# A fused attention and feed-forward block: narrower roots in the first stage, the shift, the turns and the skip parts moved

### Which function is being tuned?

```python
# x: (4, 384, 64, 64); _ln_c normalises over the 384 channels
def conv(x):                                  # x is _ln_c(input)
    x_attn, x_skip = x[:, :96], x[:, 96:]
    xn = layer_norm(x_attn) * ln_w + ln_b     # over the 96 channels
    qkv = bn(w_qkv @ xn)                      # 16 + 16 + 96
    attn = softmax(q.T @ k * 16 ** -0.5)      # 4096 x 4096 in each image
    xm = relu(concat([v @ attn.T, x_skip]))
    return bn(w_proj @ xm)                    # inv = g / sqrt(v + eps); y * inv + (b - m * inv)

x = x + conv(_ln_c(x))
t = to_tokens(x)
t = t + gelu(_ln_t(t) @ kron(c_fc_1, c_fc_2).T) @ kron(c_proj_1, c_proj_2).T
```

### What was edited?

Each chunk of the first stage now takes a root of four columns, the attention norm's alone; the input norm's variances are kept for all chunks and their root for the core's four groups is taken in one instruction of sixteen columns, behind the last low part of v. The last two chunks have a root each instead of one joint root. The two loads of the second batch norm have a semaphore of their own, and its root comes before the first stage's chunk 6. In the first stage a chunk's turn stands between the two pairs of the chunk before's maxima, and the QKV products stand elsewhere among them. The shift of the second batch norm is formed right behind the rows of segment 1, no longer in unit (2, 13), and the transfers that add it to groups 0 to 2 are issued in units (1, 5), (2, 5) and (3, 5). In group 0 the skip part stands in units 10 to 13 in place of 8, 9, 11 and 12, and in every group the first half is kept, and its factor taken, one unit later.

```diff
-KEEP_AT = 1
+KEEP_AT = 2
...
-SKIP_RELU_AT, SKIP_HIGH_AT = ((8, 9, 11, 12), (1, 4, 7, 10)), (13, 12)
-LOW_SKIP_AT = 13
-SHIFT_RESIDUAL_AT = {(3, 1): 0, (3, 5): 1, (3, 11): 2}
-N_QKV_LOADS, N_SCALE_LOADS, N_LOADS = 4, 4, 14
-TOPS_ROW_AT, BOUNDS_AT = (0, 13), (0, 14)
+SKIP_RELU_AT, SKIP_HIGH_AT = ((10, 11, 12, 13), (1, 4, 7, 10)), (14, 12)
+LOW_SKIP_AT = (15, 13)
+SHIFT_RESIDUAL_AT = {(1, 5): 0, (2, 5): 1, (3, 5): 2}
+N_QKV_LOADS, N_SCALE_LOADS, N_LOADS = 4, 2, 12
+TOPS_ROW_AT, BOUNDS_AT = (0, 14), (0, 15)
...
-WP_SCALED_AT, WP_HIGH_AT, WP_LOW_AT, SHIFT_AT = (1, 10), (1, 13), (2, 10), (2, 13)
+WP_SCALED_AT, WP_HIGH_AT, WP_LOW_AT = (1, 10), (1, 13), (2, 10)
...
# TensorE, phase_a
-                for j in range(EARLY_CHUNKS):
-                    turn_stacks(j)
-                    qkv_products(j + 2)
-                    first_maxima(j, 0, TPC)
+                turn_stacks(0)
+                qkv_products(2)
+                first_maxima(0, 0, 2)
+                turn_stacks(1)
+                first_maxima(0, 2, 2)
+                qkv_products(3)
+                first_maxima(1, 0, 2)
+                turn_stacks(2)
+                first_maxima(1, 2, 2)
+                qkv_products(4)
+                first_maxima(2, 0, 2)
+                turn_stacks(3)
+                first_maxima(2, 2, 2)
+                first_maxima(3, 0, TPC)
+                qkv_products(5)
 
                 turn_stacks(4)
                 qkv_products(6)
...
                 early_values(0)
+                early_values(1)
                 first_maxima(4, 0, 2)
-                early_values(1)
                 early_values(2)
+                early_values(3)
                 turn_stacks(5)
-                early_values(3)
+                early_values(4)
                 qkv_products(7)
+                early_values(5)
                 first_maxima(4, 2, 2)
-                early_values(4)
+                early_values(6)
                 first_maxima(5, 0, 2)
-                early_values(5)
-                early_values(6)
                 early_values(7)
...
# ScalarE
                     last = act.activation(vq[:, s, t, 0:QKV], ps[:, j % 2, t * QKV:(t + 1) * QKV], ACT.Copy,
-                                          scale=rstd[:, j, 1, t:t + 1])
+                                          scale=rstd[:, j, t:t + 1])
...
-                if i == HALF:
+                if i == HALF + 1:
                     half_factor(g)
...
             early_exponentials(2)
+            early_exponentials(3)
             stack_k(5)
-            early_exponentials(3)
+            early_exponentials(4)
             copy_stacks(5)
-            early_exponentials(4)
             early_exponentials(5)
+            early_exponentials(6)
             scale_qkv(6)
-            early_exponentials(6)
+            early_exponentials(7)
             scale_qkv(7)
-            early_exponentials(7)
+            early_exponentials(8)
             stack_k(6)
-            early_exponentials(8)
+            early_exponentials(9)
...
# VectorE
+            def set_up_shift():
+
+                v.wait_ge(w_loaded, 16 * (N_LOADS - N_SCALE_LOADS))
+                v.tensor_tensor(bn_mean, bn_mean, binv_row[:, :], ALU.mult).then_inc(mean_scaled, 1)
+                v.wait_ge(mean_scaled, 1)
+                v.tensor_tensor(shift_row[:, :], shift_row[:, :], bn_mean, ALU.subtract).then_inc(shift_step, 1)
...
-                if at == SHIFT_AT:
-                    v.tensor_tensor(bn_mean, bn_mean, binv_row[:, :], ALU.mult).then_inc(mean_scaled, 1)
-                    v.wait_ge(mean_scaled, 1)
-                    v.tensor_tensor(shift_row[:, :], shift_row[:, :], bn_mean, ALU.subtract).then_inc(shift_step, 1)
...
             def phase_b():
                 max_parts(1)
                 max_rows(1)
+                set_up_shift()
...
+            set_up_root()
             stats(6)
             stats(7)
-            set_up_root()
+            set_up_scales()
             maxima(4)
-            set_up_scales()
             maxima(5)
...
# GpSimd
-                root(rstd[:, j, :, :].rearrange("p a t -> p (a t)"), var[:, j % 2, :, :].rearrange("p a t -> p (a t)"),
-                     expo[:, 0:2 * TPC]).then_inc(a_rstd, 1)
-
-            def rstd_last():
-
-                g.wait_ge(a_var, NCH)
-                root(rstd[:, NCH - 2:NCH, :, :].rearrange("p j a t -> p (j a t)"), var[:, :, :, :].rearrange("p j a t -> p (j a t)"),
-                     expo[:, :]).then_inc(a_rstd, 1)
+                root(rstd[:, j, :], var[:, j % 2, :], expo[:, 0:TPC]).then_inc(a_rstd, 1)
+
+            def rstd_input():
+
+                root(rstd_in[:, :, :].rearrange("p j t -> p (j t)"), var_in[:, 0:NG, :].rearrange("p j t -> p (j t)"),
+                     expo[:, :]).then_inc(a_skip, 1)
...
             rstd_a(5)
-            skip_scales()
+            g.wait_ge(bn_var_ready, 2)
+            root(binv[:, 1:4], bvar[:, 1:4], expo[:, 0:3]).then_inc(set_pool, 1)
             bias_qk(5)
             split_qk(5)
-            rstd_last()
-            g.wait_ge(bn_var_ready, 2)
-            root(binv[:, 1:4], bvar[:, 1:4], expo[:, 0:3]).then_inc(set_pool, 1)
+            rstd_a(6)
+            rstd_a(7)
...
             low_v(7)
+            rstd_input()
+            skip_scales()
```

More of the change, by code:

```diff
@@ L277, in build @@
         mv = sb("mv", [P, NCH, TPC, 2, 2])
-        var = sb("var", [P, 2, 2, TPC])
-        rstd = sb("rstd", [P, NCH, 2, TPC])
+        var = sb("var", [P, 2, TPC])
+        var_in = sb("var_in", [P, NCH, TPC])
+        rstd = sb("rstd", [P, NCH, TPC])
+        rstd_in = sb("rstd_in", [P, NG, TPC])
         skip_s = sb("skip_s", [P, NG, TPC])
@@ L339, in build @@
         w_loaded = sem("w_loaded")
+        bn2_loaded = sem("bn2_loaded")
         scales_loaded = sem("scales_loaded")
@@ L453, in _ @@
             scale_loads = [
-                (bn2[:, 0, :], A["bn2_g"].rearrange("(k p) -> p k", p=P)),
-                (bn2[:, 1, :], A["bn2_v"].rearrange("(k p) -> p k", p=P)),
                 (raw_f, A["c_fc_1"].rearrange("(p j) a -> p (j a)", p=P)),
@@ L468, in _ @@
             with nc.allow_non_contiguous_dma(reason="small vectors, once"):
+                sp.dma_start(bn2[:, 0, :], A["bn2_g"].rearrange("(k p) -> p k", p=P)).then_inc(bn2_loaded, 16)
+                sp.dma_start(bn2[:, 1, :], A["bn2_v"].rearrange("(k p) -> p k", p=P)).then_inc(bn2_loaded, 16)
                 for dst, src in scale_loads:
@@ L871, in scale_qkv @@
                 act.wait_ge(qkv_ready, j + 1)
-                act.wait_ge(a_rstd, min(j + 1, NCH - 1))
+                act.wait_ge(a_rstd, j + 1)
                 if s != value_slot(j - 2) or j < 2:
@@ L887, in skip_tile @@
                 if t == 0:
-                    act.wait_ge(a_skip, 3)
+                    act.wait_ge(a_skip, 4)
                     if q >= 1:
@@ L1039, in _ @@
             early_exponentials(2)
+            early_exponentials(3)
             stack_k(5)
-            early_exponentials(3)
+            early_exponentials(4)
             copy_stacks(5)
-            early_exponentials(4)
             early_exponentials(5)
+            early_exponentials(6)
             scale_qkv(6)
-            early_exponentials(6)
+            early_exponentials(7)
             scale_qkv(7)
-            early_exponentials(7)
+            early_exponentials(8)
             stack_k(6)
-            early_exponentials(8)
+            early_exponentials(9)
             copy_stacks(6)
             stack_k(7)
-            early_exponentials(9)
+            early_exponentials(10)
             copy_stacks(7)
-            for kt in range(10, EARLY_TILES):
+            for kt in range(11, EARLY_TILES):
                 early_exponentials(kt)
@@ L1118, in set_up_root @@
             def set_up_root():
-                v.wait_ge(scales_loaded, 16 * N_SCALE_LOADS)
+                v.wait_ge(bn2_loaded, 32)
                 v.tensor_scalar(bvar[:, 1:4], bn2[:, 1, :], BN_EPS, None, ALU.add).then_inc(bn_var_ready, 1)
             def set_up_scales():
+                v.wait_ge(scales_loaded, 16 * N_SCALE_LOADS)
                 v.tensor_reduce(tops[:, 0:1], wp_raw[:, :, :].rearrange("p k n -> p (k n)"), AX.X, ALU.max,
@@ L1214, in input_variance, with attention_variance @@
                 v.wait_ge(a_stat, j * 2 + 2)
+                v.tensor_scalar(var_in[:, j, :], mv[:, j, :, 0, 1], LN_IN_EPS, None, ALU.add).then_inc(a_eps, 1)
+            def attention_variance(j):
+                v.wait_ge(a_eps, j + 1)
                 if j >= 2:
                     v.wait_ge(a_rstd, j - 1)
[L1217 to L1222, removed]
+                v.scalar_tensor_tensor(var[:, j % 2, :], var_in[:, j, :], LN_ATTN_EPS, mv[:, j, :, 1, 1],
                                        ALU.mult, ALU.add).then_inc(a_var, 1)
@@ L1508, in skip_scales @@
             def skip_scales():
-                g.tensor_scalar(skip_s[:, :, :], rstd[:, 0:NG, 0, :], SKIP_SCALE, None, ALU.mult).then_inc(a_skip, 1)
```

(6 more changed lines are left out.)

### Where does the old version spend its time?

One profiled execution on the slowest core, in us unless ns is written; L12 is line 12 of the kernel. 1 busy time (PEld: TensorE's weight loads), 2 busy tenths in 40 slices (PEclk: granted clock), 3 DMA queues, 4 the chain that ended last, 5 costly groups with the idle time before them and its releaser, 6 DMA issues.

```text
span 283.2 us, 5898 instructions; the slowest of 8 cores (279.4 to 283.2 us)
## 1 busy us (share of the span) xinstructions
PE 240.9 (85%) x2230; PEld 166.5 (59%) x2230; DVE 206.8 (73%) x543; ACT 189.7 (67%) x297; POOL 167.8 (59%) x137
## 2 busy tenths in 40 slices
PE   0247877998979899999999996997999998996884
PEld 0145653786746777677777774785688544432232
DVE  0796969976747788788887889774258897999133
ACT  2028662676388789989899995787755675757460
POOL 0058653594047878887898879596966010475600
PEclk9999985599998999999999999898899999999599
DMA  2999984000000000000000000706064200012223
GB/s 55 291 289 288 305 194 59 1 1 2 0 2 0 2 0 5 2 2 0 2 2 0 2 2 0 115 17 98 2 113 69 42 2 0 3 37 76 98 103 135
DMA packets 13820, 17.13 MB, mean 60 GB/s; under 512 B 3456, under 2 KB 12928, under 8 KB 13792
## 3 DMA queue, kind: packets, MB, share of 16 engines
q1 hardware_dynamic: 11392, 13.54, 17.4%
q0 software_dynamic: 2112, 3.15, 6.9%
q10 hardware_dynamic: 288, 0.07, 0.1%
HBM read 10.46 MB, written 3.15 MB: 48 GB/s over the span
## 4 chain that ended last, share of the span: by engine, by line
PE 62%; DVE 13%; issue 8%; ACT 7%; POOL 6%; DMA 2%; SPq 0%; DVEq 0%; ACTq 0%; POOLq 0%
PE ps L597 8%; PE ps L544 7%; PE ps L704 7%; PE ps L632 5%; PE ps L630 5%; PE ps L627 5%; PE ps L634 5%; PE ps L581 4%; PE ps L738 3%; PE ps L729 3%; DVE mxp L1235 2%; DMA ln<-in_ln 2%; ACT vq L879 2%; PE ps L754 2%; PE ps L553 2%
## 5 line engine op out<-in xcount | busy, mean ns | idle before, releaser
L1571 POOL TENSOR_TENSOR pool<-pool 128x1024 f16<-128x1024 f32 x45 | 97.4, 2171 | 37.5 <-ACT pool L954 37.2
L1230 DVE TENSOR_REDUCE mxp<-ps 128x1 f32<-128x512 f32 x96 | 64.5, 689 | 17.2 <-PE ps L544 15.5
L950 ACT ACTIVATE pool<-ps 128x1024 f16<-128x1024 f32 x45 | 46.2, 1027 | 19.2 <-PE ps L597 19.0
L954 ACT ACTIVATE pool<-ps 128x1024 f32<-128x1024 f32 x56 | 56.8, 1028 | 1.7 <-PE ps L597 1.7
L630 PE MATMUL ps<-vs,pool 128*128 128x97 f16 x360 | 53.5, 210 | 0.0
L632 PE MATMUL ps<-vs,pool 128*128 128x96 f16 x360 | 53.4, 211 | 0.0
L634 PE MATMUL ps<-vs,pool 128*128 128x97 f16 x360 | 53.4, 210 | 0.0
L992 ACT ACTIVATE pool<-ps,gelu_scale 128x512 f32<-128x512 f32 x48 | 31.0, 691 | 20.7 <-PE ps L729 20.6
L632 PEld LDWEIGHTS ps<-vs,pool 128*128 128x128 f16 x360 | 35.9, 100 | 7.5 <-issue 1.4
L544 PE MATMUL ps<-ks,qs 96*128 96x512 bf16 x96 | 37.5, 396 | 2.9 <-DVE mxp L1230 2.5
L630 PEld LDWEIGHTS ps<-vs,pool 128*128 128x128 f16 x360 | 35.7, 99 | 5.3 <-issue 0.8
(11 more groups left out here) (178 smaller groups left out, 462.7 us busy)
## 6 DMA issues: line engine op xcount, KB each, us to landing
xtok<-in_xtok SPq DMA_DIRECT2D x7, 768.0 KB, 14.2
xtok<-shift_row POOLq DMA_DIRECT2D x4, 768.0 KB, 6.8
out<-xtok SPq DMA_DIRECT2D x3, 768.0 KB, 3.6
wide<-in_x SPq DMA_DIRECT2D x8, 192.0 KB, 12.4
xtok<-in_xtok SPq DMA_DIRECT2D x4, 192.0 KB, 7.0
out<-xtok SPq DMA_DIRECT2D x4, 192.0 KB, 1.9
wp_raw<-in_w_proj_t SPq DMA_DIRECT2D x1, 576.0 KB, 8.3
fc_raw<-in_fc_t SPq DMA_DIRECT2D x3, 192.0 KB, 8.6
```

The costliest lines, as they stand in the source:

```text
L950: act.activation(p_hi[:, i % RING, :].rearrange("p (h n) -> p h n", h=KPU), scores, ACT.Exp, scale=SCALE).then_inc(high_act, 1)
L954: act.activation(p32[:, i % RING, :].rearrange("p (h n) -> p h n", h=KPU), scores, ACT.Exp, scale=SCALE).then_inc(exp_done, 1)
L1230: v.tensor_reduce(mxp[:, t, c:c + 1], ps[:, MAX_BANKS[n % 2], :], AX.X, ALU.max).then_inc(mx_free, 1)
L1571: g.tensor_tensor(p_lo[:, i % RING, :], p32[:, i % RING, :], p_hi[:, i % RING, :], ALU.subtract).then_inc(low_pool, 1)
```

### What were the times without the change?

| what | value |
|---|---|
| time, median of 3 | 285.03 us (284.69 to 285.24) |
| the profiled execution's own time | 284.99 us |
| its span on core 5 (all cores) | 283.2 us (279.4 to 283.2) |
| TensorE busy | 240.9 us (85%) |
| VectorE busy | 206.8 us (73%) |
| ScalarE busy | 189.7 us (67%) |
| GpSimd busy | 167.8 us (59%) |
| chain that ended last, by engine | PE 62%, DVE 13%, issue 8%, ACT 7%, POOL 6%, DMA 2% |
| mean granted TensorE clock, core 5 (all cores) | 0.940 (0.940 to 0.988) |

### Faster or slower?

The kernel now needs 2.4% less time.

The changed kernel takes 278.03 us (median of 4 runs) against 284.86 us for the one before in the same comparison: ratio 0.9759, 95% interval 0.9727 to 0.9791. That is 6.8 us faster; 3.3 us were forecast, and the range ended at 279.2. One of the four runs took 296.59 us, with cores of one die much slower at a lower clock; the median of four counts it, the ratio does not, and the median of the other three is 277.61 us.

The account below looks back on a forecast made before the run. The prediction saw the first stage bound by a GpSimd, ScalarE, TensorE and VectorE chain, and the shift on the chain in the third group. Terms 1.0 + 2.3 + 0.2 - 0.2 = 3.3 us gave 281.7 us, range 279.2 to 284.4.

Parts of the forecast that it names:

- The shift's term: Third group of the main loop: moving two VectorE operations off the chain was to save 2.3 us of 4.0.
- the discount: Main loop at the shift: only 2.3 of 4.0 us counted, as GpSimd and ScalarE keep some work in hand.
- The skip parts: Main loop, group 0: skip parts leaving the first units were to give perhaps 0.2 us.
- The first stage: Up to the main loop: smaller roots and moved turns, chunk 1 scaled about 1.3 us earlier, 1.0 us net.
- The estimate of the root: First stage, GpSimd: a four-column root takes 1.0 us, 0.65 us less than one of eight columns.
- The late root: GpSimd before its first low part: the sixteen-column root, about 2.9 us, falls in idle time and costs nothing.
- The transfers' cost: Main loop: the shift's transfers, issued earlier in stages where GpSimd is fuller, were to cost about 0.2 us.
- The way to the other side: First stage: TensorE waits for stacks, VectorE starves 0.7 us in four chunks, clock falls; 286 us, slower given 0.08.

### Why was the prediction wrong?

The main cause of the outcome is the place of the batch norm's shift, two small VectorE operations that stood where GpSimd was busy. With the shift alone moved, the kernel takes 279.72 us against 284.04, 4.3 us less; with shift and transfers back in their old places in the changed kernel it takes 283.86 us. The direction and this cause were as forecast, but the 3.3 us forecast were half of the 6.8 us measured, and the time, 278.03 us, lies below the range of 279.2 to 284.4.

**The shift's term, 2.3 us: the step that failed.** The prediction found a stall of 2.3 us and a low clock worth 1.7 us behind it, 4.0 together, and then took off 1.7 because "GpSimd and ScalarE keep some work in hand". They did not. In the kernel before, TensorE stood before a maximum for 2.28 us in every core, and ScalarE behind it was then idle for 2.8 to 3.8 us in one piece in every core. The 2 us behind those in which TensorE was busy for 0.29 us, in core 5, from the busy time by stretch (TensorE, its weight loads, VectorE, ScalarE, GpSimd, then the clock):

```profile
174.00:176.00 2.00, 1.43 (x11) 1.27 (x12) 1.71 (x3) 0.00 (x0) 2.00 (x2) 1.00 0.00 0
```

Nothing later made the time good. The stretch of the main loop behind the shift took 44.1 us in the six cores in which low clock followed the stall and 42.4 or 42.5 in the two in which it did not; it went to 40.1 us in the cores with one later spell of low clock left and to 38.4 us in those with none. So both prices were right, about 2.3 us for the stall and 1.7 us for the clock, and the discount was the mistake: the whole 4.0 us came in six of eight cores. In five of the changed kernel's cores 1.7 us more came, because the later spell also went away. That part is not assured: with the transfers put back, which changes nothing in the time (278.01 us), every core had the later spell.

**Why the shift was so long.** The prediction took 0.76 and 2.37 us as they stood and did not ask why two instructions of one shape differ threefold. In the new place, before GpSimd's first low part, each takes 0.56 us. In the old place each began inside a GpSimd instruction and ended about 0.4 us behind that instruction's end; the second began early in one, and so took 2.37 us. Two sums over the same tiles in the old place, with one SBUF input each, took 0.54 us each beside GpSimd's work, and the kernel took 278.48 us. So it was the wait for GpSimd and not VectorE's work that stopped TensorE. That the two SBUF inputs make the difference is read from the traces, not from a run of its own: in the kernel before an operation of the shift's kind and size with one input in PSUM takes 0.55 us inside GpSimd's work in 30 of 30 cases, and a smaller one with two wide inputs in SBUF takes 0.28 us alone and 0.94 us beside it. The Trainium skill, "SBUF — State Buffer", section "Who interferes with whom", says that VectorE and GpSimd share one pair of SBUF ports, that this pair is an exclusive lock, and that a VectorE instruction with two SBUF inputs contends with a GpSimd instruction that reads SBUF. The traces agree, 2.37 us against 0.56; GpSimd's own instructions beside the shift also grew, from 2.13 to 2.32 and 2.44 us.

**The skip parts, 0.2 us.** Moving the first group's skip part and the factor out of ScalarE's first units was worth more than forecast. In their old places the factor and a skip tile stood between ScalarE's first two units and TensorE waited 1.43 us. Put back in the changed kernel, with the few set-up steps that moved with them, they cost 1.25 us (279.28 us): 0.9 us in every core, and 1.3 to 1.6 us more in the four of eight cores in which a spell of low clock follows the gap. The prediction saw the gap's cause but priced only a share of ScalarE's time.

**The first stage, 1.0 us net.** Somewhat too large as far as unit 0. The estimate of the root, 1.0 us for four columns, is what was measured (1.01), and chunk 1 is scaled 1.0 us earlier in the median. At the end of unit 0 0.7 us is left in the median, and none in the slowest cores (81.7 us in both). The prediction passed over VectorE's set-up of the scales, 3 us that now stand before chunk 4's maxima: in four of eight cores TensorE waited 1.5 us for them, and the low clock followed. These four ended unit 0 at 80.7 to 81.7 us, the other four at 78.9 to 80.0. With that set-up put back behind those maxima the stretch ahead of unit 0 was 1.4 us shorter in the median, but the time, 277.74 us, can't be told from 278.03, as seven cores had the later spell of low clock.

**The late root and the transfers.** The sixteen-column root took 2.91 us, and GpSimd was idle for 14.7 us behind it and the three short operations that use it: it held nobody up, as forecast. The transfers' cost of 0.2 us was not found. The way to the other side, TensorE waiting for stacks with VectorE starved, did not occur on balance: the maxima of the first four chunks end at 43.9 us in the median, against 45.2. The turns' own share of that was not tried apart. Its figure of 286 us does not follow from its terms either: four times 0.7 and 1.7 us on top of 285.0 and less the other gains make 288.5 us without the shift's gain, and 286.2 only with it kept.

By parts, from separate comparisons, so an estimate: the shift 4.3 us and the skip parts 1.25 us, which leaves about 1.3 of the 6.8 us for the first stage and for the spells of low clock that come and go. The time of the slowest core does not split cleanly: put back, shift and transfers cost 5.8 us. In the median core of the profiled executions the shift is worth 4.3 us moved alone and 4.2 us put back, of 6.7 us in all. The other 2.4 us compare with the 1.0 us forecast for all the rest together, so the rest was sized too low as well.

### What carries over to other kernels?

When one instruction takes several times as long as its twin of the same shape, look at what the engine next door is doing at that moment before pricing it; on the path of an in-order engine it costs its whole wait. The gaps of TensorE of 1.4 to 2.3 us seen here cost themselves and often a spell of half clock behind them, about 1.7 us, and neither should be discounted for slack that the rows do not show. The wait shows as VectorE's busy time, not as idle time, so the duration beside that of the twin is what gives it away. Put small VectorE steps with two SBUF inputs where GpSimd is idle.

### What did the hardware show that was not expected?

Whether low clock follows a gap varies from core to core and from kernel to kernel. A gap of 1.86 us in the fourth group is in every core of every kernel. A spell of 3.4 us at the lower of the two levels, 1.2 GHz in place of 2.4, followed it in eight of eight cores before, in three of eight after, in one with the shift alone moved, in eight with only the transfers put back, in six with the two sums added, in two with the skip parts put back and in seven with the scales' set-up put back. The stall of 2.28 us at the shift's old place had a spell behind it in six of eight cores before and in five of eight with the shift put back. A spell costs 1.7 us (38.4 against 40.1 us for the same stretch). Core 3 and then core 7 of the changed kernel, behind the same gap, from the busy time by stretch:

```profile
188.00:192.00 4.00, 4.00 (x60) 3.18 (x59) 0.00 (x0) 4.00 (x7) 4.00 (x3) 1.00 0.01 2
```

```profile
188.00:192.00 4.00, 2.71 (x27) 2.35 (x28) 0.00 (x0) 4.00 (x7) 2.71 (x2) 0.69 0.23 37
```

A faster TensorE in the first stage could also hurt. The granted clock reads 1.00 in both cores there, but core 3's clock record begins only at 56.1 us, and the durations tell them apart. The same two early score products in TensorE's timeline of core 3, then of core 7:

```profile
48.13 1.03 PE L575 MATMUL ps<-qb,ks 99*128 99x512 bf16 x2 [0.51 <-DVE qb L1285]
```

```profile
47.53 0.60 PE L575 MATMUL ps<-qb,ks 99*128 99x512 bf16 x2 [0.51 <-DVE qb L1285]
```

Core 7, the faster here, came early to the maxima of chunk 4, waited 1.54 us for VectorE and then ran at half clock for 6.8 us; core 3 had no such wait and ended unit 0 1.7 us earlier. It was so in all eight cores: the four with short products at this place had the wait, the four with long ones did not. The wait was VectorE's set-up of the scales; with that put back behind chunk 4's maxima the five cores with short products ended unit 0 at 77.0 to 79.3 us and the three with long ones at 80.4 to 81.4. In such an early stretch the durations are the better witness of the clock than the column, and the mean granted clock of a core whose record begins late reads too high.
